# Row sums of the second attention layer: the low parts of both key tiles added on VectorE before the sum

## The chip, the cores and the metric

The kernel runs on one core of a Trainium2 chip. The metric is the device time of one execution in microseconds (us). The kernel before was timed three times: 1248.47, 1249.71 and 1250.39 us, median 1249.71 us. Five engines work side by side, each in its own program order, and meet only through semaphores: TensorE (PE in the profile; its weight loads are PEld), VectorE (DVE), ScalarE (ACT), GpSimd (POOL) and SyncE (SP), which issues the DMAs.

## What is computed

64 sequences of 256 rows and 512 columns, each with a context of 256 rows and 256 columns, go through two cross-attention layers and a layer norm. The part that matters here is the second layer:

```python
def _L1_xattn_ref(emb, latent, Wq, bq, Wk, bk, Wv, bv, gamma, beta):
    q = jnp.einsum('bte,ef->btf', emb, Wq) + bq
    k = jnp.einsum('bml,le->bme', latent, Wk) + bk
    v = jnp.einsum('bml,le->bme', latent, Wv) + bv
    w = jnp.einsum('bte,bme->btm', q, k) * scale
    w = jax.nn.softmax(w, axis=1)          # over the query rows t, not over the keys m
    pred = jnp.einsum('btm,bme->bte', w, v)
    x = pred + emb
    return (x - mu) * jax.lax.rsqrt(var + EPS) * gamma + beta
```

The softmax runs over the query rows, so a row of `w` over the keys does not sum to one. The bias of `v` therefore enters `pred` as (row sum of `w` over the keys) times the bias row, and the kernel needs that sum s[t] = sum over m of w[t, m].

## The kernel before

**Tiling.** A sequence is one unit of work. With P = 128 partitions, S = 256 is two tiles (ST = 2), and so is the context. `w` is held transposed, keys on partitions: `w[b][:, m, :]` is 128 keys by 256 query rows, for the two key tiles m = 0 and 1.

**High and low parts.** Products keep float32 accuracy with three TensorE passes. Each operand is held as a high part (in the type float32r, made by a copy on ScalarE) and a low part (value minus high part, made by VectorE or GpSimd). `product` (from L272, its matmul is L275) multiplies high by high, and the two mixed pairs. `w[0]` is the high part of `w`, `w[1]` the low part.

**Row sums.** `s_` (L357 to L367) multiplies `w` by the constant tile `pick`, whose columns 0, 32 and 64 are ones, into `s_bank`; summing the partitions and accumulating in PSUM gives s on three rows. It takes four matmuls (L365): high and low part of key tile 0, high and low part of key tile 1. ScalarE and VectorE then make the high and the low part of s (`s_h`, `s_l`), which `pred_` (L392) multiplies with the bias rows `bvK`.

**Order of work.** Every engine has a function `body(r)`, whose order is written out by hand and in which stages of different sequences stand next to one another. Bodies 4 to 55 are a loop of 13 trips over four bodies. On TensorE body r is `u_(r+3)`, `Pc_(r+2)`, `g_(r)`, `S1_(r)`, `S0_(r+3)`, `pred_(r-1)`, `out_(r+2)`, `v_(r+1)`, `s_(r)`, `wc_(r)`: 128 matmuls. On VectorE it runs from `s_l(r-1)` by `max0(r+3)`, `x2(r-1)`, `E0_blocks(r+3)`, `moments(r-1)`, `w_l(r)`, `variances(r-1)`, `x1(r+2)` and `y_blocks(r+2)` to `v_l(r+1)`. GpSimd makes the low parts of loaded tiles (`PT_l`, `C_l`, `yT_l`, `xT_l`, `cT_l`, all at L915), the last two steps of the layer norm (`finish`, L963 and L966) and, at the body's end, the two small steps of `scales` (`rstd` L953, `nmr` L955).

**What hangs together.** `w_l(r)` (L773) makes `w_lo` from `w_hi`; `s_(r)` and `wc_(r)` use it. `variances(r-1)` ends with `nmu` (L817), which releases `rstd` on GpSimd, then `nmr`, then `normalise` on ScalarE (L603), behind which ScalarE's queue holds `v_h`, `s_h` and `PT_h`. `x1(r+2)` (L724) and `y_blocks(r+2)` (L732) feed a transpose through DRAM (`y_dram`, back as `yT_raw`), which ScalarE splits in the next body (`yT_hi`), ahead of `exps0` (L525), whose result VectorE transposes in `E0_blocks` (L705).

Of the kernel before, what the change touches and what calls it, by code (L numbers as in the profile page):

```python
# [4 lines left out]
P = 128  # L5
NSEQ, S, D, L = 64, 256, 512, 256
H = 512
DT, LT, HT, ST = D // P, L // P, H // P, S // P
# [40 lines left out]
def build(nc, x, packed, WqT0, bq0, WkT0, WvT0, bv0, Wo0, bo0, WqT1, WkT1, bk1, Wv1, bv1, gamma, beta, out):  # L49
    f32, f32r = mybir.dt.float32, mybir.dt.float32r  # L50
    ALU, ACT, AX = mybir.AluOpType, mybir.ActivationFunctionType, mybir.AxisListType
# [4 lines left out]
    with ExitStack() as stack:  # L56
        def sb(name, shape, dt=f32, where=stack):
            return where.enter_context(nc.sbuf_tensor(name, shape, dt))

        def split(name, shape):  # L60
            return [sb(name + "_hi", shape, f32r), sb(name + "_lo", shape, f32r)]

        def sem(name):
            return stack.enter_context(nc.semaphore(name))
# [6 lines left out]
        pick = sb("pick", [P, P], f32r)  # L71
# [18 lines left out]
        w = split("w", [P, ST, S])  # L90
# [17 lines left out]
        yT = split("yT", [P, ST * DT, P])  # L108
        gcol = [sb(f"gcol{n}", [P, ST]) for n in range(2)]
        gT = sb("gT", [P, 1, S])  # L110
        srow = sb("srow", [P, S], f32r)
        nmax0, Z0 = sb("nmax0", [P, ST]), sb("Z0", [P, ST])
        rz0 = [sb(f"rz0{n}", [P, ST]) for n in range(2)]
# [33 lines left out]
        yT_hi, yT_lo = sem("yT_hi"), sem("yT_lo")  # L147
        v_full, v_hi, v_lo = sem("v_full"), sem("v_hi"), sem("v_lo")
        S1_full, S1_sum, nmax1_set, E1_set = sem("S1_full"), sem("S1_sum"), sem("nmax1_set"), sem("E1_set")
        rz1_set, w_hi, w_lo = sem("rz1_set"), sem("w_hi"), sem("w_lo")  # L150
        s_full, s_hi, s_lo = sem("s_full"), sem("s_hi"), sem("s_lo")
        wc_full, wc_hi, wc_lo = sem("wc_full"), sem("wc_hi"), sem("wc_lo")
        pred_full, x2_set = sem("pred_full"), sem("x2_set")
# [4 lines left out]
        def fp(ap):  # L158
            return ap.bitcast(f32)
# [18 lines left out]
        def first(engine, semaphore, value):  # L178

            if not isinstance(value, int) or value > 0:  # L180
                engine.wait_ge(semaphore, value)
# [89 lines left out]
        def _(pe):  # L271
# [86 lines left out]
            def s_(n):  # L358
                if not n.there():
                    return  # L360
                pe.wait_ge(w_lo, n.count())
                pe.wait_ge(gT_set, n.count())
                for t in range(ST):
                    for b in range(2):
                        last = nc.tensor.matmul(s_bank[:, 0:S], pick[:, :], w[b][:, t, :],  # L365
                                                start=(t == 0 and b == 0), stop=(t == ST - 1 and b == 1))
                last.then_inc(s_full, 1)  # L367

            def wc_(n):
# [49 lines left out]
            for l in range(LT):  # L419
                for h in range(HT):  # L420
                    last = nc.tensor.matmul(bank[0][:, l:l + 1], WkT0_s[:, h, l * P:(l + 1) * P],  # L421
                                            bcol[:, 0, h:h + 1], start=(h == 0), stop=(h == HT - 1))
# [258 lines left out]
        def _(dve):  # L681
            def minus(dst, src, hi):
                return nc.vector.tensor_tensor(dst, src, fp(hi), ALU.subtract)  # L683

            def u_l(n):
                if not n.there():
                    return
                dve.wait_ge(u_hi, n.count(2, 1))
                for l in range(LT):
                    nc.vector.scalar_tensor_tensor(uT[1][:, l, :], u_bank[:, l * S:(l + 1) * S], c0[:, l:l + 1],  # L690
                                                   fp(uT[0][:, l, :]), ALU.add, ALU.subtract).then_inc(u_lo, 1)

            def max0(n):
                if not n.there():
                    return
                dve.wait_ge(S0_full, n.count())
                nc.vector.tensor_reduce(nmax0[:, :], S0_bank[:, :].rearrange("p (a b) -> p a b", a=ST), AX.X,
                                        ALU.max, negate=True).then_inc(nmax0_set, 1)
# [12 lines left out]
            def Pc_l(n):  # L711
                if not n.there():
                    return
                dve.wait_ge(Pc_hi, n.count())
                minus(flat(PcT[1]), Pc_bank[:, :], flat(PcT[0])).then_inc(Pc_lo, 1)

            def x1(n, q):
                if not n.there():
                    return
                if q == 0:  # L720
                    dve.wait_ge(x_in[n.k % 4], n.landed(4))
                    dve.wait_ge(rz0_set, n.count())
                dve.wait_ge(out_full, n.count(2, q))
                nc.vector.scalar_tensor_tensor(R[n.k % 4][:, q, :], out_bank[q][:, :], rz0[n.k % 2][:, q:q + 1],  # L724
                                               R[n.k % 4][:, q, :], ALU.mult, ALU.add).then_inc(x1_set, 1)
# [10 lines left out]
            def dot(n, q):  # L736
                if not n.there():
                    return
                dve.wait_ge(x1_set, n.count(2, 1))
                first(dve, g_set, n.count(2, q, back=1))  # L740
                first(dve, g_full, n.count(back=2))
                nc.vector.scalar_tensor_tensor(junk[q][:, :], R[n.k % 4][:, q, :], 1.0, g1_b[:, :], ALU.mult,
                                               ALU.mult, accum_out=gcol[n.k % 2][:, q:q + 1]).then_inc(g_set, 1)
# [7 lines left out]
            def max1(n):  # L751
                if not n.there():
                    return
                dve.wait_ge(gT_set, n.count())
                dve.wait_ge(S1_full, n.count())
                E1 = S1_bank[:, :].rearrange("p (a b) -> p a b", a=ST)
                nc.vector.tensor_tensor(E1, E1, gT[:, :, :].to_broadcast([P, ST, S]), ALU.add
                                        ).then_inc(S1_sum, 1)
                dve.wait_ge(S1_sum, n.count())
                nc.vector.tensor_reduce(nmax1[:, :], E1, AX.X, ALU.max, negate=True).then_inc(nmax1_set, 1)  # L760

            def rz1_(n):
                if not n.there():
                    return
                dve.wait_ge(E1_set, n.count())
                nc.vector.reciprocal(rz1[:, :], Z1[:, :]).then_inc(rz1_set, 1)

            def w_l(n):
# [6 lines left out]
                                                          ALU.mult, ALU.subtract)  # L775
                last.then_inc(w_lo, 1)

            def s_l(n):
                if not n.there():
                    return  # L780
                dve.wait_ge(s_hi, n.count())
                minus(srow[32:33, :], s_bank[32:33, 0:S], srow[32:33, :]).then_inc(s_lo, 1)

            def wc_l(n):
                if not n.there():
                    return
                dve.wait_ge(wc_hi, n.count())
                minus(flat(wcT[1]), wc_bank[:, :], flat(wcT[0])).then_inc(wc_lo, 1)

            def x2(n, q):  # L790
                if not n.there():
                    return
                dve.wait_ge(pred_full, n.count(2, q))
                nc.vector.tensor_tensor(R[n.k % 4][:, q, :], pred_bank[q][:, :], R[n.k % 4][:, q, :], ALU.add  # L794
                                        ).then_inc(x2_set, 1)
# [8 lines left out]
            def stats_ready(n):  # L804
                if n.there():
                    dve.wait_ge(stats_set, n.count(2, 1))

            def variances(n):
                if not n.there():
                    return  # L810
                for q in range(ST):
                    last = nc.vector.bn_aggr(mv[:, q, :], stats[:, q, :])
                last.then_inc(mv_step, 1)
                dve.wait_ge(mv_step, n.count())
                first(dve, norm_set, n.count(back=1))
                nc.vector.tensor_scalar(ve[:, :], mv[:, :, 1], EPS, None, ALU.add)
                nc.vector.tensor_scalar(nmu[:, :], mv[:, :, 0], -1.0, None, ALU.mult).then_inc(mv_set, 1)  # L817
# [62 lines left out]
            def body(r, u=True):  # L880
                s_l(r.plus(-1))
                wc_l(r.plus(-1))
                dot(r.plus(1), 0)
                dot(r.plus(1), 1)
                if u:
                    u_l(r.plus(3))
                Pc_l(r.plus(2))
                max1(r)
                max0(r.plus(3))
                x2(r.plus(-1), 0)  # L890
                E0_blocks(r.plus(3))
                x2(r.plus(-1), 1)
                rz1_(r)
                moments(r.plus(-1))
                stats_ready(r.plus(-1))
                w_l(r)
                variances(r.plus(-1))
                x1(r.plus(2), 0)
                x1(r.plus(2), 1)
                y_blocks(r.plus(2))  # L900
                v_l(r.plus(1))

            body(Seq(0), u=False)
            for r in range(1, LOOP_FROM):
                body(Seq(r))
# [149 lines left out]
```

## Time and profile before

| | us |
|---|---|
| median of three runs | 1249.71 |
| the profiled execution's own time | 1247.58 |
| its span, first to last instruction | 1245.8 |

| engine | busy us | share of the span | instructions |
|---|---|---|---|
| PE | 1206.5 | 97% | 8304 |
| PEld | 1116.0 | 90% | 8304 |
| DVE | 892.8 | 72% | 1874 |
| ACT | 699.2 | 56% | 1545 |
| POOL | 926.9 | 74% | 713 |

The own time of the profiled execution is 1.78 us over its span; the median of the timed runs is 2.13 us above it. Matmuls overlap in the pipeline, so the duration of one matmul record is longer than the spacing from one to the next; what a matmul takes of TensorE's time is read from the spacing or from the chain of waits, which cuts the overlaps away. Records of neighbouring VectorE instructions overlap a little too (by about 0.08 us).

### The profile page before, as it was taken

The numbers are of one execution on the slowest core, as the hardware profiler recorded it, in microseconds if no ns is written. First come the engines' busy times: TensorE is split into PE (matmuls) and PEld (weight loads), VectorE is DVE, ScalarE is ACT, GpSimd is POOL, SyncE is SP. The second block draws the span as 40 slices with busy tenths as digits, with TensorE's granted clock in tenths as the row PEclk, the third lists the DMA queues.
The fourth block names the chain that finished last, engine by engine and source line by source line (L and its number), as shares of the span: only waits on it lengthen the run. The fifth ranks groups of instructions, "written<-read, shape, count | busy, mean of one in ns | idle before, by whom it ended". The sixth has DMA issues, their size and how long they took to land.

```text
span 1245.8 us, 25385 instructions
## 1 busy us (share of the span) xinstructions
PE 1206.5 (97%) x8304; PEld 1116.0 (90%) x8304; DVE 892.8 (72%) x1874; ACT 699.2 (56%) x1545; POOL 926.9 (74%) x713
## 2 busy tenths in 40 slices
PE   6989999999999999999999999999999999999984
PEld 5779999999999999999999999999999999999973
DVE  1447777777777777777777777777777777777763
ACT  2436556555656655565665556565555656555542
POOL 2436778778777877887787788778778877877764
PEclk8999999999999999999999999999999999999998
DMA  8346556656656655665666566566656655665431
GB/s 329 104 142 210 175 201 222 196 188 210 227 168 207 222 195 185 219 219 170 206 222 195 184 216 221 175 202 220 197 182 219 219 180 199 219 196 186 153 119 51
DMA packets 121727, 241.36 MB, mean 194 GB/s; under 512 B 13920, under 2 KB 79456, under 8 KB 113120
## 3 DMA queue, kind: packets, MB, share of 16 engines
q1 hardware_dynamic: 120816, 240.18, 58.0%
q10 hardware_dynamic: 880, 0.79, 0.2%
q8 instruction: 17, 0.28, 0.1%
q14 instruction: 14, 0.11, 0.0%
HBM read 157.03 MB, written 83.89 MB: 193 GB/s over the span
## 4 chain that ended last, share of the span: by engine, by line
PE 92%; POOL 2%; DMA 2%; DVE 1%; issue 1%; ACT 1%; ACTq 0%; POOLq 0%; SPq 0%; DVEq 0%
PE bank L275 85%; PE bank L392 2%; PE bank L365 2%; DMA beta_b<-in_beta 1%; PE bank L344 1%; PE bank L402 1%; PE bank L408 1%; POOL PT_lo L915 0%; POOL Y L963 0%; DVE stats L802 0%; POOL yT_lo L915 0%; POOL Y L966 0%; PE bank L421 0%; ACT Y L603 0%; POOL rstd L953 0%
## 5 line engine op out<-in xcount | busy, mean ns | idle before, releaser
L915 POOL TENSOR_TENSOR PT_lo<-PT_raw,PT_hi 128x512 fp32r<-128x512 f32 x64 | 82.6, 1291 | 192.6 <-ACT PT_hi L482 192.6
L603 ACT ACTIVATE Y<-R,nmr,rstd 128x512 f32<-128x512 f32 x128 | 97.5, 809 | 184.5 <-POOL nmr L955 184.5
L915 POOL TENSOR_TENSOR xT_lo<-IN,xT_hi 128x1024 fp32r<-128x1024 f32 x64 | 154.2, 2409 | 24.7 <-ACT xT_hi L482 24.7
L915 POOL TENSOR_TENSOR yT_lo<-yT_raw,yT_hi 128x1024 fp32r<-128x1024 f32 x64 | 154.1, 2407 | 21.4 <-ACT yT_hi L482 21.4
L963 POOL TENSOR_TENSOR Y<-Y,gamma_b 128x512 f32<-128x512 f32 x128 | 162.8, 1294 | 3.7 <-ACT Y L603 3.7
L966 POOL TENSOR_TENSOR Y<-Y,beta_b 128x512 f32<-128x512 f32 x128 | 163.4, 1299 | 0.0
L275 PE MATMUL bank<-yT_hi,A_hi 128*128 128x256 f32 x512 | 144.5, 282 | 4.9 <-POOL yT_lo L915 4.9
L275 PE MATMUL bank<-yT_lo,A_hi 128*128 128x256 f32 x512 | 144.9, 283 | 0.0
L275 PE MATMUL bank<-yT_hi,A_lo 128*128 128x256 f32 x512 | 144.7, 283 | 0.0
L275 PE MATMUL bank<-xT_hi,A_hi 128*128 128x256 f32 x512 | 144.1, 281 | 0.0
L275 PE MATMUL bank<-xT_lo,A_hi 128*128 128x256 f32 x512 | 144.0, 281 | 0.0
L275 PE MATMUL bank<-xT_hi,A_lo 128*128 128x256 f32 x512 | 143.7, 281 | 0.0
L794 DVE TENSOR_TENSOR R<-bank,R 128x512 f32<-128x512 f32 x128 | 88.4, 691 | 76.2 <-PE bank L275 75.9
L517 ACT ACTIVATE uT_hi<-bank,c 128x256 fp32r<-128x256 f32 x128 | 53.6, 470 | 115.8 <-PE bank L275 115.8
L690 DVE SCALAR_TENSOR_TENSOR uT_lo<-bank,c,uT_hi 128x256 fp32r<-128x256 f32 x128 | 56.0, 479 | 74.6 <-ACT uT_hi L517 74.6
L275 PEld LDWEIGHTS bank<-yT_hi,A_hi 128*128 128x128 f32 x512 | 97.3, 190 | 9.2 <-POOL yT_lo L915 6.2
L275 PE MATMUL bank<-Bv_lo,PcT_hi 128*128 128x512 f32 x256 | 102.0, 399 | 0.0
L275 PE MATMUL bank<-Bv_hi,PcT_hi 128*128 128x512 f32 x256 | 101.4, 396 | 0.5 <-DVE PcT_lo L683 0.4
L275 PE MATMUL bank<-V_lo,wcT_hi 128*128 128x512 f32 x256 | 101.5, 397 | 0.0
L275 PE MATMUL bank<-V_hi,wcT_lo 128*128 128x512 f32 x256 | 100.9, 394 | 0.0
L275 PE MATMUL bank<-V_hi,wcT_hi 128*128 128x512 f32 x256 | 100.6, 393 | 0.0
L275 PE MATMUL bank<-Bv_hi,PcT_lo 128*128 128x512 f32 x256 | 100.3, 392 | 0.0
(116 smaller groups left out, 4199.0 us busy)
## 6 DMA issues: line engine op xcount, KB each, us to landing
IN<-in_packed SPq DMA_DIRECT2D x64, 1024.0 KB, 5.7
R<-in_x SPq DMA_DIRECT2D x64, 512.0 KB, 6.3
y_dram<-y_blk SPq DMA_DIRECT2D x256, 128.0 KB, 2.4
yT_raw<-y_dram SPq DMA_DIRECT2D x64, 512.0 KB, 3.6
out<-Y SPq DMA_DIRECT2D x64, 512.0 KB, 3.5
E_dram<-E_blk SPq DMA_DIRECT2D x256, 64.0 KB, 1.8
PT_raw<-E_dram SPq DMA_DIRECT2D x64, 256.0 KB, 2.7
WqT_s<-in_WqT SPq DMA_DIRECT2D x2, 1024.0 KB, 11.5
```

The lines of the kernel that those rows point to most:

```text
L275: last = nc.tensor.matmul(dst, stat(a, t), mov(b, t), start=(first and t == 0 and n == 0), stop=(t == k - 1 and n == 2))
L344: last = nc.tensor.transpose(g_bank[:, q * P:(q + 1) * P], gcol[n.k % 2][:, q:q + 1].to_broadcast([P, P]), ident[:, :])
L365: last = nc.tensor.matmul(s_bank[:, 0:S], pick[:, :], w[b][:, t, :], start=(t == 0 and b == 0), stop=(t == ST - 1 and b == 1))
L392: nc.tensor.matmul(dst, srow[:, q * P:(q + 1) * P], bvK[:, :], start=True, stop=False)
L402: last = nc.tensor.matmul(dst[:, k * L:(k + 1) * L], WqT[:, h, d * P:(d + 1) * P], WkT[:, h, :], start=(h == 0), stop=(h == HT - 1))
L517: nc.scalar.activation(uT[0][:, l, :], u_bank[:, l * S:(l + 1) * S], ACT.Identity, bias=c0[:, l:l + 1]).then_inc(u_hi, 1)
L603: nc.scalar.activation(Y[n.k % 2][:, q, :], R[n.k % 4][:, q, :], ACT.Identity, bias=nmr[:, q:q + 1], scale=rstd[:, q:q + 1]).then_inc(Y_se ...
L690: nc.vector.scalar_tensor_tensor(uT[1][:, l, :], u_bank[:, l * S:(l + 1) * S], c0[:, l:l + 1], fp(uT[0][:, l, :]), ALU.add, ALU.subtract). ...
L794: nc.vector.tensor_tensor(R[n.k % 4][:, q, :], pred_bank[q][:, :], R[n.k % 4][:, q, :], ALU.add).then_inc(x2_set, 1)
L915: return nc.gpsimd.tensor_tensor(dst, src, fp(hi), ALU.subtract)
L963: nc.gpsimd.tensor_tensor(y[:, q, :], y[:, q, :], gamma_b[:, :], ALU.mult).then_inc(Y_mul, 1)
L966: last = nc.gpsimd.tensor_tensor(y[:, q, :], y[:, q, :], beta_b[:, :], ALU.add)
```

## The change

The two low parts of `w` enter the same sum with the same stationary tile. The changed kernel adds them on VectorE into a new tile `w_los` and multiplies three tiles instead of four.

```diff
+        w_los = sb("w_los", [P, S], f32r)
...
             def s_(n):
                 if not n.there():
                     return
-                pe.wait_ge(w_lo, n.count())
+                pe.wait_ge(w_los_set, n.count())
                 pe.wait_ge(gT_set, n.count())
-                for t in range(ST):
-                    for b in range(2):
-                        last = nc.tensor.matmul(s_bank[:, 0:S], pick[:, :], w[b][:, t, :],
-                                                start=(t == 0 and b == 0), stop=(t == ST - 1 and b == 1))
+                for t, part in enumerate((w[0][:, 0, :], w[0][:, 1, :], w_los[:, :])):
+                    last = nc.tensor.matmul(s_bank[:, 0:S], pick[:, :], part, start=(t == 0), stop=(t == 2))
                 last.then_inc(s_full, 1)
...
+            def w_low_sum(n):
+                if not n.there():
+                    return
+                dve.wait_ge(w_lo, n.count())
+                first(dve, s_full, n.count(back=1))
+                nc.vector.tensor_tensor(w_los[:, :], fp(w[1][:, 0, :]), fp(w[1][:, 1, :]), ALU.add
+                                        ).then_inc(w_los_set, 1)
...
                 w_l(r)
                 variances(r.plus(-1))
+                w_low_sum(r)
                 x1(r.plus(2), 0)
                 x1(r.plus(2), 1)
                 y_blocks(r.plus(2))
```

On TensorE, between the last matmuls of `v_(r+1)` and the first of `wc_(r)`, before:

```order
L275 MATMUL bank<-yT_lo,A_hi 128x256
L275 MATMUL bank<-yT_hi,A_lo 128x256
L365 MATMUL bank<-w_hi,pick 128x256 [waits gT_set,w_lo]
L365 MATMUL bank<-w_lo,pick 128x256
L365 MATMUL bank<-w_hi,pick 128x256
L365 MATMUL bank<-w_lo,pick 128x256
L275 MATMUL bank<-w_hi,C_hi 128x256 [waits E0_set]
L275 MATMUL bank<-w_lo,C_hi 128x256
```

and the same place in the changed kernel:

```order
L276 MATMUL bank<-yT_lo,A_hi 128x256
L276 MATMUL bank<-yT_hi,A_lo 128x256
L365 MATMUL bank<-w_hi,pick 128x256 [waits gT_set,w_los_set]
L365 MATMUL bank<-w_hi,pick 128x256
L365 MATMUL bank<-w_los,pick 128x256
L276 MATMUL bank<-w_hi,C_hi 128x256 [waits E0_set]
L276 MATMUL bank<-w_lo,C_hi 128x256
```

One of the four matmuls is gone, and the wait is for the new semaphore. On VectorE, from the end of `w_l(r)` over `variances(r-1)` to `y_blocks(r+2)`, in the third body of the loop, before:

```order
L773 SCALAR_TENSOR_TENSOR w_lo<-bank,rz,w_hi 128x256
L812 BN_AGGR mv<-stats 128x2 x2
L816 TENSOR_SCALAR ve<-mv 128x2 [waits norm_set,mv_step]
L817 TENSOR_SCALAR nmu<-mv 128x2
L724 SCALAR_TENSOR_TENSOR R<-bank,rz,R 128x512 [waits out_full,rz0_set,x_in2]
```

and in the changed kernel:

```order
L772 SCALAR_TENSOR_TENSOR w_lo<-bank,rz,w_hi 128x256
L819 BN_AGGR mv<-stats 128x2 x2
L823 TENSOR_SCALAR ve<-mv 128x2 [waits norm_set,mv_step]
L824 TENSOR_SCALAR nmu<-mv 128x2
L782 TENSOR_TENSOR w_los<-w_lo 128x256 [waits s_full,w_lo]
L723 SCALAR_TENSOR_TENSOR R<-bank,rz,R 128x512 [waits out_full,rz0_set,x_in2]
```

The addition stands behind `nmu` and ahead of `x1`; nothing else moved.

## Rows read from the trace of the kernel before

**Rows 1.** The page: engine totals, and the chain that ended last, by engine

```profile
PE 1206.5 (97%) x8304; PEld 1116.0 (90%) x8304; DVE 892.8 (72%) x1874; ACT 699.2 (56%) x1545; POOL 926.9 (74%) x713
...
PE 92%; POOL 2%; DMA 2%; DVE 1%; issue 1%; ACT 1%; ACTq 0%; POOLq 0%; SPq 0%; DVEq 0%
```

**Rows 2.** Busy time by stretch: stretch, length, engines' busy us, clock, DMA, GB/s

```profile
182.60:1090.30 907.70, 907.62 (x6403) 848.38 (x6402) 690.67 (x1453) 540.53 (x1200) 723.50 (x550) 1.00 0.61 202
```

**Rows 3.** The chain that ended last: start us, us on the chain, what

```profile
97.02 1.30 POOL PT_lo L915
...
112.20 0.47 PE bank L365 x4
...
1165.53 0.47 PE bank L365 x4
```

**Rows 4.** Timeline of VectorE, one body: start us, us, engine, instruction, [idle before]

```profile
599.06 0.88 DVE L773 SCALAR_TENSOR_TENSOR w_lo<-bank,rz,w_hi 128x256 fp32r<-128x256 f32 x2
...
600.30 0.16 DVE L817 TENSOR_SCALAR nmu<-mv 128x2 f32<-128x2 f32 x1
600.53 1.41 DVE L724 SCALAR_TENSOR_TENSOR R<-bank,rz,R 128x512 f32<-128x512 f32 x2
602.07 1.25 DVE L732 STREAM_TRANSPOSE y_blk<-R 128x1024 f32<-128x1024 f32 x1
603.65 0.69 DVE L683 TENSOR_TENSOR vT_lo<-bank,vT_hi 128x512 fp32r<-128x512 f32 x1 [0.34 <-ACT vT_hi L482]
```

**Rows 5.** Timeline of TensorE's weight loads: the first load of `s_` there

```profile
602.42 0.19 PEld L365 LDWEIGHTS bank<-w_hi,pick 128*128 128x128 f32 x1
```

**Rows 6.** Lines with shapes kept apart: xcount, busy us, mean ns, idle before

```profile
L683 DVE TENSOR_TENSOR srow<-bank,srow 1x256 fp32r<-1x256 f32 x64 | 26.7, 418 | 4.8 <-ACT srow L482 2.9
```

**Rows 7.** Timeline of VectorE and GpSimd around 52 us, at the start

```profile
52.34 2.21 DVE L683 TENSOR_TENSOR V_lo<-Wv_s,V_hi 128x1024 fp32r<-128x1024 f32 x1
...
52.17 1.29 POOL L915 TENSOR_TENSOR C_lo<-IN,C_hi 128x512 fp32r<-128x512 f32 x1
```

**Rows 8.** Timeline of GpSimd, 600 to 620 us

```profile
600.54 0.70 POOL L953 TENSOR_TENSOR rstd<-ve,half 128x2 f32<-128x2 f32 x1 [0.49 <-DVE nmu L817]
...
604.49 1.29 POOL L915 TENSOR_TENSOR PT_lo<-PT_raw,PT_hi 128x512 fp32r<-128x512 f32 x1 [2.98 <-ACT PT_hi L482]
...
616.83 1.30 POOL L915 TENSOR_TENSOR cT_lo<-IN,cT_hi 128x512 fp32r<-128x512 f32 x1
```

**Rows 9.** Timeline of ScalarE and VectorE, 610 to 619 us

```profile
610.62 1.06 ACT L482 ACTIVATE yT_hi<-yT_raw 128x1024 fp32r<-128x1024 f32 x1 [0.78 <-DMA yT_raw<-y_dram]
...
613.85 0.20 ACT L525 ACTIVATION_READ_ACCUMULATOR E<-bank,nmax 128x1 f32 x1
...
614.21 0.70 DVE L705 STREAM_TRANSPOSE E_blk<-E 128x512 f32<-128x512 f32 x1
...
615.23 0.69 DVE L794 TENSOR_TENSOR R<-bank,R 128x512 f32<-128x512 f32 x1 [0.27 <-PE bank L275]
...
618.35 0.16 DVE L817 TENSOR_SCALAR nmu<-mv 128x2 f32<-128x2 f32 x1
618.44 1.41 DVE L724 SCALAR_TENSOR_TENSOR R<-bank,rz,R 128x512 f32<-128x512 f32 x2
```

**Rows 10.** Chain and timeline of the last bodies

```profile
1181.43 0.71 POOL rstd L953
...
1207.71 2.35 POOL yT_lo L915
...
1214.71 0.50 PE bank L365 x4
...
1224.91 0.16 DVE L817 TENSOR_SCALAR nmu<-mv 128x2 f32<-128x2 f32 x1
...
1224.70 0.45 PE L365 MATMUL bank<-w_hi,pick 128*128 128x256 f32 x1 [2.95 <-DVE w_lo L773]
...
1225.59 0.41 PE L275 MATMUL bank<-w_hi,C_hi 128*128 128x256 f32 x1
```

More of the change, by code:

```diff
@@ L149, in build @@
         S1_full, S1_sum, nmax1_set, E1_set = sem("S1_full"), sem("S1_sum"), sem("nmax1_set"), sem("E1_set")
-        rz1_set, w_hi, w_lo = sem("rz1_set"), sem("w_hi"), sem("w_lo")
+        rz1_set, w_hi, w_lo, w_los_set = sem("rz1_set"), sem("w_hi"), sem("w_lo"), sem("w_los_set")
         s_full, s_hi, s_lo = sem("s_full"), sem("s_hi"), sem("s_lo")
```

## The prediction, made before the changed kernel ran

> **What bounds the kernel now.** I read the page first. The reader is to see that the chain that ended last runs 92% of the span through PE, and that PE is busy for 97% of it, where DVE has 72% and POOL 74% [rows 1]. Next comes the table of stretches: in the 50 bodies from 182.6 to 1090.3 us PE is busy 907.62 of 907.70 us at full granted clock, 18.15 us a body for 128 matmuls [rows 2]. So in the steady part nothing is ever waited for by TensorE, and the time is the number of its matmuls times their spacing. Then the chain itself: from the end of a `PT_lo` at 98.3 us it is PE without a break, and the four matmuls of `s_` stand on it with 0.47 us each time, the first at 112.20 and the last at 1165.53 us, 59 blocks at 18.15 us [rows 3]. Only in the last bodies do DVE, POOL and ACT carry the chain [rows 10]. Last I read the timelines of DVE, ACT and POOL over one body, since the change gives DVE work, and what is hidden there hides only while its loops close within a body of TensorE.
>
> **What the change removes.** One matmul of four in each `s_`. Four cost 0.47 us on the chain [rows 3], so one costs 0.1175 us (its record is longer, but the records overlap). On the path are the 59 blocks from 112.20 to 1165.53 us, 59 x 0.1175 = 6.93 us, and the block at 1214.71 us, where four cost 0.50 us, so 0.12 us more [rows 10]. The block of body 0 lies ahead of the `PT_lo` that the chain passes at 97.02 us, and those of bodies 60 and 61 lie beside POOL and DVE steps; they save nothing. A body becomes 18.15 - 0.12 = 18.03 us long.
>
> **What it adds.** One VectorE addition of 128x256 elements a body, both inputs in SBUF, between `nmu` and `x1`. No row shows this shape. The nearest is the subtraction of 1x256 elements at 418 ns [rows 6]; taking off the 0.08 us by which neighbouring records overlap, it occupies DVE for 0.34 us, and that is my value. The other near row is `V_lo`, the only operation of DVE with two SBUF inputs: 128x1024 elements in 2.21 us. It began at 52.34 us, while a subtraction of POOL ran from 52.17 to 53.46 us; from POOL's end to its own end at 54.55 us is 1.09 us for 1024 elements, so 1.06 ns an element, which is a quarter of 1.09, 0.27 us, for 256 and some start-up [rows 7]. If instead the 2.21 us are its own pace, 256 elements cost 0.55 us. The bounds are thus 0.27 and 0.55 us with nothing in the way, and I keep 0.34, which both the shorter reading of `V_lo` and the 418 ns row come near.
>
> **Where the addition lies.** `s_` now waits for it. `nmu` starts at 600.30 us, and the first weight load of `s_` at 602.42 us, when TensorE has come to it [rows 4, 5]. The addition starts some 0.09 us after `nmu` starts (`x1` does so at 618.44 after 618.35 [rows 9]) and its record ends about 0.42 us later, at 600.81. Even with the load 0.12 us earlier the wait ends 1.4 us before TensorE asks. So nothing new on PE: the cover is `v_(r+1)`. Behind the addition on DVE stand `x1`, `y_blocks` and `v_l`. `v_l` waits 0.34 us for ACT today [rows 4], so the delay ends there for what follows on DVE. But `y_blocks` is late by up to 0.34 us, and with it the trip through DRAM.
>
> **The first loop that must still close: x1, y_blk, DRAM, yT_hi, E, E_blk, x2, moments, w_lo, nmu, x1.** From `x1` at 600.53 to the end of `y_blk` at 603.32 it takes 2.79 us; to `yT_hi` at 610.62 another 7.30 (ACT stands waiting for this DMA); to the end of E at 614.05 3.43 and to `E_blk` 0.1; from `E_blk` at 614.21 to `nmu` at 618.35 4.14 less the 0.27 that DVE waits for PE at 615.23, so 3.87; and 0.09 to `x1`: 17.58 us [rows 4, 9]. With the addition 17.92, against 18.03 that TensorE needs. It closes, with 0.1 us to spare. A DMA that lands late by a few tenths eats into the 1.4 us of cover and is paid back over the next bodies.
>
> **The second: rstd, nmr, Y, PT_hi, POOL's chain up to cT_lo, and rstd again.** Today `rstd` starts 0.24 us after `nmu`, having waited 0.49 us, and POOL's `cT_lo` ends at 618.13, 0.22 us before `nmu` starts [rows 8, 9]. From `rstd` at 600.54 to 618.13 it is 17.59 us. `V_lo` showed that DVE with two SBUF inputs stands still while POOL reads SBUF [rows 7]. The addition starts 0.09 us after `nmu` and so 0.15 us before `rstd`; I take it that whoever comes first goes first, so `rstd` waits for the addition, about 0.17 us, and `cT_lo` of the next body then ends at about the moment when the next addition wants to start (-0.22 + 0.12 + 0.17 = +0.07 against +0.09). The loop is 17.59 + 0.33 (the addition, then `rstd`) = 17.92 us, again under 18.03.
> The rule of the Trainium skill ("SBUF — State Buffer", section "Who interferes with whom") is the same mechanism and speaks against this change: a DVE instruction with two SBUF inputs contends with a GpSimd instruction that reads SBUF, and the one that issues second is blocked fully until the first is done. The trace agrees, with 2.21 us where 1.09 were left after POOL's end. What it would do here if the order came out the other way is the third rival.
>
> **The end of the program.** Here DVE and POOL are on the chain. In body 60 the chain goes through `rstd` at 1181.43: +0.17. In body 61 it goes through `x1` and `y_blk` to the `yT_lo` at 1207.71: +0.34. In body 63 PE stands idle 2.95 us for `w_lo` and starts `s_` at 1224.70; now it has to wait for `nmu` (starts 1224.91) and the addition, to 1225.00 + 0.42 + 0.05 = 1225.47: +0.77, of which the missing matmul gives back a quarter of 1225.59 - 1224.70, 0.22 [rows 10]. Together +1.06 us.
>
> **The sum.** -6.93 - 0.12 + 1.06 = -5.99 us, on the profiled execution's own 1247.58 (span 1245.8): 1241.6. The median of the runs lies 2.13 us above that execution, so the forecast is 1249.71 - 6.0 = 1243.7 us.
>
> **Rivals.**
> *A loop becomes the bound.* If the addition takes 0.55 us, the first loop is 17.58 + 0.55 = 18.13 us, 0.10 over TensorE's 18.03; or if `rstd` is held for the addition's whole record and a little more, 0.52 us, the second is 18.11. Over 59 bodies 0.09 x 59 = 5.3 us, less the 1.4 us of cover that is used up first: 3.9 of the 6 us are gone, 1247.6 us; half of that excess gives 1245. For it: 0.1 us is little to spare. Against it: 1.09 us for 1024 elements.
> *The full saving without the tail.* If in the last bodies the steps behind DVE have slack that the chain does not show, the time is 1249.7 - 7.05 = 1242.6 us. It belongs to the forecast's own range.
> *Slower: POOL goes first.* If the addition meets the read port at the moment when `rstd` or a late `cT_lo` has it, it waits until `rstd` ends, 0.24 + 0.69 = 0.93 us after `nmu`, and then needs its own 0.34: `x1` starts at +1.27 and not at +0.09. The first loop is then 17.58 + 1.18 = 18.76 us, 0.6 us longer than a body of before. Over 59 bodies this is 36 us less 1.4: 1284 us. A hit adds 0.84 us to the 17.92: the loop becomes the bound once more than one body in eight is hit (0.11 / 0.84), and the kernel slower than before beyond one in four (0.23 / 0.84). For it: the two starts are only 0.15 us apart, and `cT_lo` comes to lie against the addition. Against it: `nmu` releases `rstd` over a semaphore and DVE needs none.
> *Nothing measurable.* Part of the first rival, 1247.5 to 1250, where the loops take just what the matmul gives.
>
> **Chances and range.** Forecast 0.68; a loop bound with part of the gain kept 0.12; the loops take nearly all 0.10; slower by POOL going first 0.10. A difference below 0.2% (2.5 us) can't be told from no change here, so faster means under 1247.2: 0.68 + 0.12 = 0.80; the same 0.11; slower 0.09. The forecast's own range is 1242.3 to 1245.2 (the tail at nothing or doubled, and 1 us for the runs' own spread). For 8 in 10 I take in the part where a loop eats half: 1241.5 to 1247.2.
>
> **What would show each step.** PE: three matmuls of `s_`, 0.35 us on the chain, and 18.03 us a body with no idle time. DVE: the addition at about 424 ns, starting 0.09 us after `nmu`; `x1` at about +0.43. POOL: `rstd` starting, or lasting, 0.17 us later, and the idle time ahead of it (0.49 us) mostly gone. The first rival would show as PE idle ahead of `s_`, `v_` or `Pc_` in the steady part; the slower one as additions of 1 us or more, and `yT_hi` moving later body by body until PE waits for `yT_lo` or the addition. The forecast is wrong if TensorE is idle in the steady part at all, or if the chain's share of L365 does not fall by a quarter.

## The result, and the profile after

The changed kernel takes 1247.41 us (median of 22 runs, 1244.76 to 1249.75), the one before 1249.36 us in the same 22 rounds. The ratio is 0.9981 with a 95% interval of 0.9974 to 0.9989: 2.4 us faster, give or take 1 us, where 6.0 were forecast (to 1243.7 us). The profiled execution took 1245.95 us (span 1244.2). The time lies outside the stated range, whose upper end was 1247.2 us.

The page of the changed kernel, the totals and the chain that ended last:

```profile
PE 1199.4 (96%) x8240; PEld 1108.3 (89%) x8240; DVE 914.1 (73%) x1938; ACT 698.8 (56%) x1545; POOL 932.4 (75%) x713
...
PE 81%; DMA 6%; DVE 5%; ACT 2%; issue 2%; POOL 2%; SPq 1%; ACTq 0%; POOLq 0%; DVEq 0%
```

The 64 matmuls are gone and PE is 7.1 us less busy than in [rows 1]. But the chain has left PE in places: 81% against 92%, and DMA and DVE now hold 11% of it. The table of stretches (columns as in [rows 2]) says where to look:

```profile
182.60:1090.30 907.70, 905.66 (x6385) 846.09 (x6384) 710.62 (x1508) 543.42 (x1206) 729.42 (x554) 1.00 0.61 203
1090.30:1163.00 72.70, 71.63 (x501) 65.98 (x500) 55.38 (x119) 41.97 (x96) 57.84 (x44) 1.00 0.58 187
```

TensorE now stands still for 2.0 us in the stretch in which it stood still for 0.1, and for 1.1 us in the short one behind it (before: 72.62 of 72.70 busy). A simple way to find the bodies in question is to set the starts of `nmu`, one a body, of both traces side by side. How many us the changed kernel is ahead of the one before:

| nmu of body | start before | changed kernel ahead by |
|---|---|---|
| 3 | 146.01 | 0.35 |
| 8 | 237.36 | -1.11 |
| 55 | 1090.17 | 4.54 |
| 60 | 1181.19 | 3.73 |
| 64 (the last) | 1235.64 | 1.64 |

Between bodies 8 and 55 it gains 5.65 us in 47 bodies, 0.12 a body, just the matmul. Between bodies 3 and 8 it loses 1.5 us, between 55 and 60 0.8 us, and in the last four bodies 2.1 us. The first two places are the entry into the hardware loop (bodies 4 to 55) and its exit. These are differences of one execution of each kernel. The kernels of experiments 8 and 9 run the same code as the changed kernel up to body 51, and take 92.21 and 91.42 us from body 3 to body 8, where the changed kernel took 92.81 and the one before 91.36. So how much is lost at the entry varies from run to run, between 0.1 and 1.5 us.

The operations themselves, from the lines with shapes kept apart:

```profile
L782 DVE TENSOR_TENSOR w_los<-w_lo 128x256 fp32r<-128x256 f32 x64 | 26.9, 420 | 0.2 <-issue 0.2
L961 POOL TENSOR_TENSOR rstd<-ve,half 128x2 f32<-128x2 f32 x64 | 51.0, 797 | 41.6 <-DVE nmu L824 41.6
```

The addition takes 420 ns, so the trace has the price that was forecast.

**What stops TensorE at the exit.** The chain of waits through body 56 (start us, us on the chain, what), which in the kernel before is PE without a break but for 0.08 us:

```profile
1086.04 1.42 DVE R L723 x2
1087.48 1.26 DVE y_blk L731
1088.75 0.30 SPq L222
1089.10 0.43 SPq L222
1089.57 0.44 SPq L222
1090.06 3.57 DMA y_dram<-y_blk
1093.65 3.67 DMA yT_raw<-y_dram
...
1098.30 0.61 ACT cT_hi L481
1098.92 0.95 ACT xT_hi L481
1099.87 0.91 ACT E L524 x4
1100.80 0.71 DVE E_blk L704
1101.56 0.59 DVE R L801
```

This is the first of the prediction's two loops, link by link. `x1`, `y_blk`, the trip through DRAM, ScalarE's copies, E, `E_blk`; and then `R` of L801, the second `x2`. The timeline shows it meeting TensorE:

```profile
1100.80 0.71 DVE L704 STREAM_TRANSPOSE E_blk<-E 128x512 f32<-128x512 f32 x1 [1.20 <-ACT E L524]
...
1101.48 0.67 DVE L801 TENSOR_TENSOR R<-bank,R 128x512 f32<-128x512 f32 x1
...
1101.51 0.39 PE L276 MATMUL bank<-Bv_hi,PcT_lo 128*128 128x512 f32 x1
1102.30 0.47 PE L276 MATMUL bank<-Bv_hi,PcT_hi 128*128 128x512 f32 x1 [0.40 <-DVE R L801]
```

`out_` writes into the bank that `x2` reads, so it waits for `x2(r-1)` of its bank. The second `x2` stands behind `E_blk` on VectorE, `E_blk` waits 1.20 us for E, and TensorE stops for 0.40 us. It never gets as far as waiting for the sum: the place at which the prediction looked for the cover is not the first place at which a late loop reaches TensorE.

**Why there.** The DMA issues of SyncE in the steady part of before, and at the exit in the changed kernel:

```profile
603.34 1.75 SPq L221 DMA_DIRECT2D y_dram<-y_blk  x4
```

```profile
1088.75 3.15 SPq L222 DMA_DIRECT2D y_dram<-y_blk  x4
1107.70 2.74 SPq L222 DMA_DIRECT2D y_dram<-y_blk  x4
1126.44 2.44 SPq L222 DMA_DIRECT2D y_dram<-y_blk  x4
1144.81 2.02 SPq L222 DMA_DIRECT2D y_dram<-y_blk  x4
```

Four issues take 1.75 us in the loop and 3.15 behind it, and the trip from the end of `y_blk` to `yT_hi` takes 8.61, 8.40 and 8.04 us where the mean of 44 steady bodies is 7.38 (none over 7.62). The kernel before has the same lateness in its trace (8.73, 7.74, 8.31 us). It got away with it, since its bodies are 0.12 us longer and its loop 0.33 us shorter.

Slow issues are one form of the lateness and not its cause. In the kernel with the late addition (experiment 3) the issues of the same place take 1.75 us and the trips are as late (8.79, 8.20 and 8.09 us), since the transfer to `y_dram` lands later:

```profile
1087.53 1.75 SPq L222 DMA_DIRECT2D y_dram<-y_blk  x4
1092.68 0.34 SPq L226 DMA_DIRECT2D yT_raw<-y_dram  x1
```

From the first issue to the issue of the read it is 5.15 us here and 4.90 in the changed kernel; in the steady bodies of both it is 3.71. At the entry too the issues take 1.75 us where the changed kernel's longest trip (9.03 us) begins. Why the transfer is late in these places no run shows.

**What the loop costs, in all kernels.** A body that this loop sets can be told by `E_blk` starting 3.78 us before `nmu`, the least that occurs (experiments 10 and 11 change this order and are left out here). In these bodies the time from `nmu` to `nmu` is the trip plus a fixed part. The fixed part at the exit (bodies 56 to 59, where the loop sets them) is

| kernel | fixed part, us |
|---|---|
| before; three matmuls and no addition (experiment 1) | 9.99 to 10.02 |
| changed; addition alone (2); addition from PSUM (6) | 10.32 to 10.34 |
| late addition (3, 5) | 9.99 to 10.03 |
| two additions (7) | 10.66 to 10.67 |
| no addition behind the loop (9), bodies 57 to 59 | 9.99 to 10.00 |

So an addition in front of `x1` costs this loop 0.33 us each time it runs, one behind `y_blocks` costs it nothing, and neither the fourth matmul nor the second SBUF input matters to it. With a body of TensorE of 18.03 us the changed kernel's loop is the longer one once the trip is over 18.03 - 10.34 = 7.69 us. How long the trip is in these bodies differs from run to run, and that part of the loss is not the addition's.

### The profile page after: what moved, and what is told of

Read it like the earlier page. It is cut to its first block, busy times and chain, and to the rows that moved or that the text cites. A ratio compares the mean times of both kernels' runs of the same rounds, so it can differ in the third digit from the quotient of the medians.

```text
span 1244.2 us, 25384 instructions
## 1 busy us (share of the span) xinstructions
PE 1199.4 (96%) x8240; PEld 1108.3 (89%) x8240; DVE 914.1 (73%) x1938; ACT 698.8 (56%) x1545; POOL 932.4 (75%) x713
## 4 chain that ended last, share of the span: by engine, by line
PE 81%; DMA 6%; DVE 5%; ACT 2%; issue 2%; POOL 2%; SPq 1%; ACTq 0%; POOLq 0%; DVEq 0%
PE bank L276 75%; DMA yT_raw<-y_dram 2%; PE bank L391 2%; DMA y_dram<-y_blk 2%; PE bank L365 2%; DMA beta_b<-in_beta 1%; DVE stats L809 1%; PE bank L345 1%; DVE R L723 1%; SPq L222 1%; DVE y_blk L731 1%; ACT xT_hi L481 1%; DVE R L801 1%; ACT E L524 1%; PE bank L401 1%
## 5 line engine op out<-in xcount | busy, mean ns | idle before, releaser
L801 DVE TENSOR_TENSOR R<-bank,R 128x512 f32<-128x512 f32 x128 | 88.4, 690 | 69.9 <-PE bank L276 67.5
L481 ACT ACTIVATE yT_hi<-yT_raw 128x1024 fp32r<-128x1024 f32 x64 | 67.9, 1061 | 78.9 <-DMA yT_raw<-y_dram 78.9
```

The lines of the kernel that those rows point to most:

```text
L481: return nc.scalar.activation(dst, src, ACT.Copy, **kw)
```

## The experiments

The edits are abridged. Each kernel was timed against the kernel before in the same rounds; ratios are to it, with the 95% interval in brackets, and 0.001 is 1.25 us. "Exit" is the time from `nmu` of body 55 to `nmu` of body 60 in the profiled execution: 91.02 us before, 91.83 in the changed kernel, and 5 x 18.03 = 90.15 if TensorE never waits with 127 matmuls a body.

**1. The matmul alone.**

```diff
-        for t in range(ST): for b in range(2): matmul(s_bank, pick, w[b][:, t, :])
+        for t, part in enumerate((w[0][:, 0, :], w[0][:, 1, :], w[1][:, 0, :])): matmul(s_bank, pick, part)
```

> Edit: the kernel before with three matmuls in s_ instead of four and no addition; the low part of key tile 1 is left out of the row sum. Theory L (the loop x1, y_blk, DRAM, yT_hi, E, E_blk, w_lo, nmu, x1 binds in the bodies around the entry and the exit of the hardware loop, where the trip through DRAM is late, and the addition lengthens just that loop): without the addition the matmul's saving comes out nearly whole, 50 steady bodies x 0.12 us and 0.3 us in the last bodies, 6 to 6.5 us less than before. Rival M (the saving of a matmul itself is worth less over the whole program than in the steady part): 2 to 3 us less than before, as the changed kernel.

1242.94 us, ratio 0.9956 (0.9941 to 0.9971): 5.5 us less, in an interval from 3.6 to 7.4. Most of the saving is real, so M falls. Whether it is whole the interval can't tell, but in the trace it is not: the exit takes 91.47 us, where TensorE alone would need 90.15, with trips of 8.78, 8.22 and 8.70 us. Its waits of TensorE between 120 and 1175 us (engine, line, waited for, total us, times, longest):

```profile
PE bank L275 <- DVE R L792: 2.0, 3, 1.3
```

So even without the addition a saved matmul is worth nothing in the bodies that the loop through DRAM sets.

**2. The addition alone**, with the four matmuls of before in `s_`.

> Edit: the changed kernel, which makes the addition and waits for it, but with the four matmuls of before. Theory L: the addition is free in the steady bodies (18.15 us a body, as before) and costs 0.34 us in each of some 7 bodies at the loop's entry and exit and 1.3 us in the last bodies: 3 to 4 us more than before. Rival M: only the last bodies cost, 1 to 1.3 us more than before. Rival P (the read port shared with GpSimd, which makes rstd 0.80 us long where it took 0.69): GpSimd is late by 0.1 us a body and this shows as idle time of TensorE in steady bodies.

1251.0 us, ratio 1.0023 (1.0012 to 1.0034): 2.9 us more. Together with experiment 1 this adds up to the changed kernel (-5.5 + 2.9 = -2.6, measured -2.4), so nothing shows that the two parts disturb each other (the intervals are 1 to 2 us wide either way). The interval, 1.5 to 4.2 us, leaves out the upper end of the other reading (1 to 1.3 us) only just. In the profiled execution, the fastest of the eleven, the forecast of theory L is hidden: the entry takes 91.10 us (before 91.36), the exit 91.15 (91.02), and 1.0 us stands in the last bodies. Its exit trips were shorter than before's (8.40, 7.93 and 7.58 us, together 0.87 less), and three additions of 0.33 us are 0.99: that leaves 0.12, and 0.13 was measured. The steady part is untouched (907.70 of 907.70 us busy), so P falls as it was put.

**3 and 4. The addition where VectorE has time, and its control.**

```diff
-  pe:  s_(r); wc_(r)                     act: v_h; s_h; PT_h
+  pe:  wc_(r); s_(r)                     act: v_h; PT_h; s_h
-  dve: variances; w_low_sum; x1; x1; y_blocks; v_l
+  dve: variances; x1; x1; y_blocks; w_low_sum; v_l
```

(`wc_` then waits for `w_lo` itself and `w_h` for `s_full`.)

> Edit: the changed kernel with the addition behind y_blocks, where VectorE waits 0.3 us for vT_hi, wc_ ahead of s_ on TensorE so that the sum is asked for 1.4 us later, and PT_hi ahead of the copy of s on ScalarE. Theory L: x1 and y_blk are no longer delayed, so entry and exit of the loop cost what they did before, and in the last body wc_ no longer stands behind the sum: 6 to 8 us less than before. Rival P or M: no better than the changed kernel, 2 to 3 us less than before.

> Edit: the kernel before with only the new order (wc_ ahead of s_, PT_hi ahead of the copy of s), four matmuls and no addition: the control of the kernel with the late addition. Theory L: nothing in the steady bodies, and in the last body wc_ no longer stands behind the four matmuls of the sum at 0.22 us each: 0 to 1.2 us less than before. Rival: the order itself brings the gain, if this one comes out 4 us or more below before.

The late addition: 1246.41 us, ratio 0.9987 (0.9978 to 0.9996). It missed its forecast of 6 to 8 us. The control says what happened: the order alone, 1251.75 us, ratio 1.0032 (1.0018 to 1.0046), 4.0 us more than before, where a gain of 0 to 1.2 us was expected. Its trace is level with before's up to body 60 (0.6 us ahead) and 6.2 us behind at the last `nmu`: in the short last bodies, which have no `u_` and no `S0_`, the chain runs through the copy of s, which now comes later, and its trip for sequence 63 took 9.37 us, where 7.46 were taken before; how much of the 6.2 us is which is open. Against its own control the kernel with three matmuls and the late addition is 5.6 us faster, what the matmul alone brings (5.5), so the addition costs nothing measurable there. The interval of this difference is about 2 us either way. That the price of the addition is one of place and not of work rests more firmly on the fixed part of the loop above: 9.99 to 10.03 us at the exit with the addition behind `y_blocks`, 10.34 with it in front of `x1`.

**5. The old order in the last three bodies**, the late addition in all others.

> Edit: the kernel with the late addition (behind y_blocks, wc_ ahead of s_, PT_hi ahead of the copy of s), but s_ ahead of wc_ again in the bodies 61 to 63, and in body 63 the addition directly behind w_lo. In the late-addition kernel nmu of body 60 started 5.2 us earlier than before and nmu of body 63 only 3.0 us, since the short last bodies wait for the sum. Theory L: the last 2 us come back, 5 to 6.5 us less than before (about 1243), the best of all with the full result. Rival (noise of the trips through DRAM decides the tail, not the order): as the late-addition kernel, about 1246.

1245.34 us, ratio 0.9962 (0.9948 to 0.9975), 4.7 us less than before: the lowest ratio of a kernel with the full result, though its interval still touches that of the changed kernel. The reason that was given for it is not borne out: from body 60 to the last `nmu` its trace takes 56.8 us, as the late addition's did (56.6).

**6. One input from PSUM.**

```diff
-  nc.vector.tensor_tensor(w_los[:, :], fp(w[1][:, 0, :]), fp(w[1][:, 1, :]), ALU.add)
+  nc.vector.tensor_tensor(w_los[:, :], S1_bank[:, 0:S], fp(w[1][:, 1, :]), ALU.add)
```

> Edit: the changed kernel, but the addition takes one input from the PSUM bank of the scores and not w_lo of key tile 0, so that only one input is in SBUF; its length on VectorE should stay at 0.42 us, and the low part in the row sum is another. Theory L: rstd goes back from 0.80 to 0.69 us and nothing else moves, the time stays within 0.1% of the changed kernel's, about 1.5 to 2.5 us less than before. Rival P (the blocked rstd costs the missing time): 4 us or more less than before.

This kernel leaves the low part of key tile 0 out of the sum and adds what the PSUM bank of the scores holds in its place, so its row sums are wrong; it is there for its time alone.

The lines of this kernel:

```profile
L961 POOL TENSOR_TENSOR rstd<-ve,half 128x2 f32<-128x2 f32 x64 | 44.5, 695 | 46.0 <-DVE nmu L824 46.0
L782 DVE TENSOR_TENSOR w_los<-bank,w_lo 128x256 fp32r<-128x256 f32 x64 | 26.7, 417 | 0.2 <-issue 0.2
```

`rstd` is back at 695 ns, so it was the second SBUF input that held GpSimd up, and only for 0.10 us a body. The time, 1245.99 us, ratio 0.9972 (0.9961 to 0.9983), 3.5 us less than before, lies between the two expectations, 1.1 us under the changed kernel with overlapping intervals. Whether the port costs anything over the program, up to 2.8 us by these intervals, stays open; it doesn't cost the missing 3.6.

**7. The addition twice**, once into a tile that nobody reads.

> Edit: the changed kernel with the same addition made twice (once into a tile that nobody reads). Theory L with the slack read from the changed kernel (E_blk starts 4.0 us before nmu in the mean where 3.78 is its least, so the loop takes 17.8 us and has 0.25 us to spare): the loop becomes 18.1 us and binds in every body, 0.1 us x 50 less 1 us of cover, and 0.34 us in each of 7 bodies and the tail, 5 to 8 us more than the changed kernel, TensorE idle in steady bodies. By the prediction's sum (0.1 us to spare) it would be 12 to 18 us more. Rival (the loop has no such limit): 2 to 3 us more, and PE busy throughout the steady part.

1251.11 us, ratio 1.0010 (0.9999 to 1.0021): 3.6 us more than the changed kernel, below the 5 to 8 expected and far below the 12 to 18 that the prediction's own sum would have. The mechanism shows all the same. In the changed kernel `E_blk` starts 3.78 us before `nmu`, its least, in 5 of the bodies 2 to 59, and these are the ones round entry and exit; with two additions it does so in 30. TensorE's waits for R between 120 and 1175 us become

```profile
PE bank L277 <- DVE R L803: 4.1, 7, 1.0
```

in place of 3.1 us in 5. So the loop had more to spare in steady bodies than I had reckoned: with a fixed part of 10.67 us and this kernel's mean steady trip of 7.24 it takes 17.91 us, under 18.03. A second addition still fits in most steady bodies, and only one of the seven waits (body 22) lies in the steady part.

**8. Leaving the loop four bodies earlier** (`LOOP_TRIPS` 12 in place of 13).

> Edit: the changed kernel with 12 trips of the hardware loop in place of 13, so that the four bodies 52 to 55 are written out behind it. Theory L: the slow DMA issues (four in 3.1 us where 1.75 is usual) and the long bodies of 18.4 to 18.9 us move four bodies forward, from bodies 56 to 58 to bodies 52 to 54, since they come from running code for the first time; the time stays within 2 us of the changed kernel. Rival (they come from the data or from the end of the loads): they stay at body 56.

```profile
1016.39 1.75 SPq L222 DMA_DIRECT2D y_dram<-y_blk  x4
...
1034.80 2.91 SPq L222 DMA_DIRECT2D y_dram<-y_blk  x4
...
1053.45 2.84 SPq L222 DMA_DIRECT2D y_dram<-y_blk  x4
```

The long bodies (18.40, 18.65 and 18.43 us) stand four bodies earlier, at 52 to 54; bodies 56 to 59 are at 17.96 to 18.03 us. In the first of them the issues take 1.75 us and the transfer lands late, in the other two the issues are slow. The lateness belongs to the exit of the loop and not to the data or the last loads. This kernel was run once, with 1247.86 us, so its time says little.

**9. No addition behind the loop.**

```diff
+        summed = n.base is not None or n.k < 56
-        parts: w_hi 0, w_hi 1, w_los
+        parts: w_hi 0, w_hi 1, w_los if summed else w_lo 0
```

> Edit: the changed kernel without the addition in the bodies 56 to 63, behind the hardware loop; s_ there multiplies the low part of key tile 0 in its third matmul, so the low part of key tile 1 is left out of the row sum in those eight bodies. Theory L: the 48 bodies of the loop keep their additions and lose nothing by it; the long bodies at the exit get 0.3 us shorter each and the tail about 1.3 us or more: 1.5 to 2.5 us less than the changed kernel, 4 to 5 us less than before. Rival (the addition costs evenly in all bodies): 8 bodies of 64 give back 0.4 us, 2 to 3 us less than before as the changed kernel.

1244.0 us, ratio 0.9964 (0.9951 to 0.9977): 4.5 us less than before, 2.1 less than the changed kernel, inside L's range; an even cost would have given 0.4. Taken at their medians, 8 of the 64 additions bear some two thirds of the price (2.1 of 3.1 us). But the difference to the changed kernel has an interval of 0.2 to 4.0 us, so the even cost is not ruled out by the times. What the trace adds is the fixed part of the loop, which falls from 10.33 us in body 56 to 9.99 in bodies 57 to 59. Its trips were late even so (8.77 to 8.10 us); the exit has 91.42 us and the last four bodies 56.9, where the changed kernel had 56.5.

**10. Both x2 ahead of E_blk.**

```diff
-  x2(r-1, 0); E0_blocks(r+3); x2(r-1, 1)
+  x2(r-1, 0); x2(r-1, 1); E0_blocks(r+3)
```

> Edit: the changed kernel with E_blk behind both x2 on VectorE (before: between them). Theory C (in the long bodies TensorE is stopped not by the sum of w but by the second x2, which stands behind E_blk on VectorE and frees the bank for out_; its cover is only 0.5 us): TensorE's waits for R <- bank, R vanish from the long bodies, the rest is carried by the larger cover of the sum; but E_blk and all behind it start 0.7 us later in every body. 1 us less to 1 us more than the changed kernel, 1 to 4 us less than before. Rival (TensorE is stopped by the sum w_los itself): the waits for R stay where they are, or were never the cause, and the time gets worse by 2 us or more since nmu and the addition are later.

In this kernel TensorE has no wait for R any more; between 120 and 1175 us it has one wait in all, 1.2 us for `PT_lo` at the entry. The stretch of the exit:

```profile
1090.30:1163.00 72.70, 72.70 (x515) 67.99 (x514) 57.42 (x123) 42.86 (x96) 58.91 (x46) 1.00 0.57 191
```

PE is busy for 72.70 of 72.70 us where the changed kernel had 71.63, and the exit takes 90.14 us, TensorE's own time. At `nmu` of body 60 it is 6.29 us ahead of before, near the whole forecast gain. Part of this is luck: the exit trips were 7.96, 7.85 and 8.01 us, shorter than the changed kernel's 8.61, 8.40 and 8.04, with which the loop (fixed part 10.18 us here) would have been up to 0.8 us over TensorE's body. The entry is the harder test, with trips of 8.16 and 9.22 us against 8.20 and 9.03: there too no wait for R is left where the changed kernel had two, of 0.93 and 1.12 us, but TensorE waits 1.2 us for `PT_lo` instead. So C holds as to the place: what stopped TensorE was the bank that the second `x2` frees. Where a trip is long enough, TensorE stops at the next place. The time is 1246.91 us, ratio 0.9997 (0.9985 to 1.0008), 0.4 us less than before where 1 to 4 were expected; in the trace the last four bodies take 5.6 us more than before.

**11. The same, with the old order from body 59 on** and the last addition directly behind `w_lo`.

> Edit: the changed kernel with E_blk behind both x2 in the bodies up to 58 and between them, as in the changed kernel, from 59 on; in body 63 the addition directly behind w_lo. With E_blk behind both x2 everywhere, nmu of body 59 + 1 started 6.3 us earlier than before, the whole gain that the matmuls can give, and the last bodies lost 5 us again. Theory C: the first part stays (TensorE has no waits for R in the long bodies) and the tail costs no more than the changed kernel's 2 us: 4 to 5 us less than before. Rival (what is saved ahead of the last bodies is lost there whatever their order): 1 to 2 us less than before.

1245.19 us, ratio 0.9974 (0.9964 to 0.9985), 3.2 us less: between the expectations. No wait for R is left here either; at the entry TensorE waits 0.18 us for `w_los`, the stop that the prediction looked for, and 0.31 us for `PT_lo`. The last four bodies still take 6.2 us more than before in the profiled execution.

**The last bodies stay partly open.** From body 60 to the last `nmu` the traces take 54.1 to 61.2 us, and 54.45 before. The four bodies of the changed kernel are 0.33, 0.39, 0.90 and 0.48 us longer than before's, 2.1 us together where 1.06 were forecast. Two things vary there. The trips through DRAM of sequences 62 and 63 take 7.2 to 9.6 us, by no rule that I found; before had 7.41 and 7.46, the changed kernel 7.89 and 7.51. And the clock: in both kernels PE waits over 4 us for the last `yT_lo` and then runs `v_(63)`. The chain, before and after:

```profile
1210.11 4.60 PE bank L275 x24
```

```profile
1207.09 5.49 PE bank L276 x24
1212.58 0.49 PE bank L365 x3
...
1222.95 0.34 DVE w_los L782
1223.29 0.04 issue
1223.33 1.01 PE bank L365 x3
```

The same 24 matmuls take 0.89 us longer, which shows in the third of the four bodies; without it the last bodies would have cost 1.2 us, near the forecast. Over them the granted clock is 0.50 in the changed kernel, the 1.2 GHz level, and 0.63 before, where it fell only after the first microsecond. This is not the addition's doing: in the kernels with the addition alone and with two additions the clock over these 24 matmuls is 0.63 and 0.62, and they take as long as before (4.38 and 4.45 us from the first of them to the next matmul, 4.40 before, 5.29 in the changed kernel). What draws the one or the other, these runs don't settle.

## Why the prediction was wrong

- **The steady body: right.** 18.03 us for 127 matmuls, three matmuls of `s_` in 0.36 us on the chain, and 5.65 us gained in 47 bodies.
- **The addition's length and place: right.** 420 ns, 0.07 us after `nmu` starts; `x1` at +0.40 (forecast +0.43). `s_` in the last body starts 0.55 us after `nmu` (forecast 0.56).
- **The second loop: closes, as forecast.** `rstd` starts on time and lasts 0.10 us longer, where 0.17 was reckoned, and `cT_lo` ends 0.06 to 0.26 us before `nmu` in nearly all steady bodies, not 0.07 after. So this loop too had more room than its sum gave, and the idle time ahead of `rstd` (41.6 us in all, 44.4 before) is not mostly gone. POOL never went first; the slower rival did not occur.
- **The first loop: the step that failed.** Its sum was made from one steady body with a trip of 7.30 us, and was then used for all 59. In the bodies round entry and exit of the hardware loop the trip takes 7.7 to 9.0 us, and with the fixed part measured above (10.34 us) the loop is 18.0 to 19.4 us long, where TensorE needs 18.03. There a shorter TensorE body gives nothing and the addition is paid in full. TensorE waited 3.1 us in five such bodies of the changed kernel, against 0.2 us before. The trace of before had it: bodies of 18.83, 18.61, 18.75 and 18.31 us among those of 18.15. The table of stretches, cut at 182.6 and 1090.3 us, leaves three of them out and averages the fourth away.
- **The same sum, for the steady body: too long, to the other side.** It put the fixed part at 17.92 - 7.30 = 10.62 us, and 10.34 was measured: `x1` to the end of `y_blk` takes 2.69 us where nothing holds it up (put at 2.79), E to `E_blk` 0.03 (0.10), `E_blk` to `nmu` 3.78 (3.87), and `nmu` to `x1` 0.07 without the addition (0.09). The spare time at a trip of 7.30 us was 0.39 us and not 0.11. That steady bodies came out as forecast was right by more than the prediction knew.
- **The cover: the second miss in the same step.** The 1.4 us at `s_` were read correctly, but a late loop reaches TensorE earlier, at the second half of `out_(r+2)`, which waits for the second `x2`. That `x2` started at 615.23 and took 0.69 us [rows 9]; TensorE began the matmuls that need it at 616.43 us. The cover is 0.5 us. Experiment 10, which changes that order alone, has no wait for R left, though with long trips at the entry TensorE then waits for `PT_lo`.
- **In numbers.** The removal was put at 7.3 us (6.93 + 0.12 + 0.22) and measured 5.5 (3.6 to 7.4). The addition was put at 1.3 us (0.17 + 0.34 + 0.77) and measured 2.9 (1.5 to 4.2), or 3.1 as the difference of the changed kernel and experiment 1. At these medians half of the missing 3.6 us is on either side, but 7.3 lies inside the first interval, and 1.3 outside the second by 0.2 only. In the profiled executions, where 1.6 us were gained in all, the forecast 6.0 less 3.0 for the added waits of TensorE and 1.0 for what the last bodies cost beyond their forecast leaves 2.0.
- **The rival that came nearest** was "a loop becomes the bound", with the right loop and about the right time. Its reason was wrong: it wanted an addition of 0.55 us and an excess in every body, and what there was is an addition of the forecast length and an excess in a few. That its time fits so well is luck.

## What to carry to other kernels

Before an operation is called hidden by a loop's slack, take the slack of the longest bodies and not of a typical one: list one instruction's starts over all iterations and look at every body that is longer than the rest, above all at the entry and exit of a hardware loop. Then follow lateness forward to the first place where it can stop the bounding engine; a buffer that an engine frees (here a PSUM bank) is often asked for sooner than the value that the change is about. A short operation in front of a transfer can cost more than a long one behind it: of two places for the same addition, ask which has a DMA waiting behind.

## What the runs showed of the hardware

- The transfer of `y_blk` to DRAM is late in the first bodies behind the loop. Its four issues from SyncE took 2.0 to 3.15 us there in the changed kernel and 1.75 in the loop, or they took 1.75 and landed up to 1.4 us later (experiment 3), and this moved with the exit (experiment 8). It is not so for all code that runs for the first time: in bodies 0 to 3, ahead of the loop, the same issues take 1.75 us. The queues of the changed kernel between 1080 and 1150 us (queue, kind: packets, MB, share) carry, beside the data,

```profile
q8 instruction: 4, 0.07, 0.4%
q14 instruction: 3, 0.02, 0.1%
```

  and none of this kind between 600 and 670 us; between 90 and 230 us, round the entry, there are 7 and 6 of them. That the loading of code is what delays the transfer fits this and wasn't tested by itself.
- Two SBUF inputs on VectorE hold up GpSimd for less than the rule suggests. The Trainium skill ("SBUF — State Buffer", section "Who interferes with whom") has the second to issue blocked fully until the first is done. `rstd` began 0.17 us after the addition, whose record had 0.25 us to go, and became 0.10 us longer (797 against 695 ns with one input in PSUM; from its start to the start of `nmr` 876 against 773 ns). The direction is the rule's; of the size the measurement decides.
- After 4.36 us without a matmul TensorE ran 24 matmuls in 5.49 us at a granted clock of 0.50, after 4.08 us the same 24 in 4.60 us at 0.63. The length of the idle time alone does not decide it: after 5.36 us (experiment 2) the clock over them was 0.63, after 3.80 us (experiment 3) 0.50.
